# Rope attention on one core: every score for the maxima taken once, in the same order of work

## The chip, the cores and the metric

The kernel runs on one core of a Trainium2 chip. A core has a matrix engine (TensorE, PE in the rows; PEld is its loading of weights), a vector engine (VectorE, DVE), a scalar engine (ScalarE, ACT), GpSimd (POOL) and a queue of transfers (SyncE, SP), which run side by side and wait for one another through semaphores. Matmuls write to PSUM, eight banks of 512 float32 columns on 128 partitions. The metric is the time of one execution on the device in microseconds (us), lower is better.

## The reference, cut to what matters

Two layers of a transformer over 2048 tokens of 256 numbers: a rope attention of 16 heads, a routed feed forward, a decaying linear attention and a ternary feed forward. The change lies in the first alone:

```python
q = jnp.einsum('bsd,hkd->bhsk', x, wq.reshape(H, dk, D))      # H = 16, dk = 16, S = 2048
k = jnp.einsum('bsd,hkd->bhsk', x, wk.reshape(H, dk, D))
v = jnp.einsum('bsd,hkd->bhsk', x, wv.reshape(H, dk, D))
q = _apply_rope(q, sin, cos)
k = _apply_rope(k, sin, cos)
scores = jnp.einsum('bhqk,bhsk->bhqs', q, k) / jnp.sqrt(jnp.asarray(dk, x.dtype))
scores = jnp.where(causal, -jnp.inf, scores)
attn = jax.nn.softmax(scores, axis=-1)
out = jnp.einsum('bhqs,bhsv->bqhv', attn, v).reshape(B, S, H * dk)
```

## The kernel before, in words

The attention works in 16 steps: four groups of four heads, each over four chunks of 512 queries. Every score is computed twice. First for the **maxima** ("max"): a piece is 128 queries (partitions) against up to 512 keys for two heads, two matmuls that stand in two halves of the array and write two banks (`score_piece`). Two small matmuls for each head add the causal mask where the piece touches the diagonal (L1053), and VectorE reduces the two banks to a maximum per row (`reduce_piece`, L962). At a step's end the maxima are turned by four transposes ("shift", L1062), copied by ScalarE and sent as two extra rows beside the queries. Then come the scores again, now transposed and with the maximum subtracted ("exp", L1073, 128 keys by 512 queries, a pair for two heads); ScalarE takes their exponentials (L1019), GpSimd cuts off what lies above the diagonal, and TensorE multiplies them with the values ("values", L1091, in halves of 256 columns), which also gives the sums. At a step's end the result is turned back ("turn", L1101) and divided on VectorE.

TensorE, VectorE, ScalarE and GpSimd all follow one list of entries, which the program makes before it builds the kernel. `attention_order` searches with assumed costs for the order of the kinds of entry; `moves` says for each kind when it could begin, which of the seven banks it takes (the ones that come free first) and what it does to the engines' times. A last pass, `repeated`, then goes through the kinds in this order. For each "max" entry it looks at the time in which TensorE would wait for the next entry and at how much matmul work lay in the stretch just before (`WINDOW`, `DENSE`, `EARLY`), and gives the entry a number `again` from 0 to 4. The piece's pair of matmuls is then issued `again` times more, with the same operands and into the same banks, each overwriting the last; only the final pair signals VectorE (L1043). There are 320 pieces and 121 such repeats.

Waits: a piece waits for VectorE to have reduced what stood in its banks (`red`), a pair of scores for ScalarE to have read its banks (`exp`), values for the exponentials and, at the diagonal, for GpSimd. Before the first entry stand four matmuls that do no needed work (`WARM`).

Of the kernel before, what the change touches and what calls it, by code (L numbers as in the profile page):

```python
# [602 lines left out]
def pieces(cq):  # L603


    return [(t, p, pr, GN if p < cq else P * (t + 1))
            for t in range(GT) for p in range(cq + 1) for pr in range(HG // 2)]
# [4 lines left out]
MAXIMA = [(s, piece) for s, (_, cq) in enumerate(STEPS) for piece in pieces(cq)]  # L612
# [2 lines left out]

SWITCH, MASKS, SEEN, FREE, TURN, ROWS, CUT, LOAD = 0.09, 0.14, 0.3, 0.1, 0.45, (5.4, 3.6), 1.0, 30.0
SECOND_LOAD, PARTS = 70.0, 4.0
WINDOW, DENSE, EARLY = 3.4, (0.75, 0.62), 75.0
BEAM = 250
LIFT, PROJECT, NORM = 0.95, 3.6, 9.5  # L620
pair = lambda w: 0.012 + 0.437e-3 * w
# [5 lines left out]
def halves(b):  # L627

    return [HALF, WIDTHS[b] - HALF] if BLOCKS[b][1] and WIDTHS[b] > HALF else [WIDTHS[b]]
# [122 lines left out]
def promise(s):  # L752

    n = s.front // len(FRONT)
    left = FRONTS * len(FRONT) - s.front
    turns = 2 * len(STEPS) - s.shifted - s.turned
    ends = [s.pe + MAX_PE[s.m] + EXP_PE[s.e] + VALUES_PE[s.b] - (values_of(HALF) if s.half else 0.0)
            + turns * (TURN + 0.1) + left * 1.85 + 3.0,
            s.dve + MAX_DVE[s.m] + (len(STEPS) - s.turned) * 0.75 + left * 4.1 + 8.0,
            s.act + EXP_ACT[s.e] + (len(STEPS) - s.shifted) * 0.55 + (len(STEPS) - s.summed) * 0.5 + 6.0]  # L760
    late = max(s.pe, s.normed[FRONT_STEP[n]], s.front_at) + left * 6.0 \
        if n < FRONTS and FRONT_STEP[n] < len(s.normed) else 0.0
    return max(*ends, late) + 0.5 * sum(ends)


def attention_order():

    first = State(0.0, 3.0, 0.0, "", 0, 0, 0, 0, 0, 0, 0, 0, (0.0,) * 4 + (PARTS,) * (POOL - 4), (0.0,) * NB, (), (),
                  (), (), (), (), 0.0, None)
    beam = [first]  # L770
    for _ in range(len(MAXIMA) + 2 * len(BLOCKS) + sum(len(halves(b)) for b in range(len(BLOCKS)))
                   + 2 * len(STEPS) + FRONTS * len(FRONT)):
        best = {}
        for s in beam:
            for _, _, new in moves(s):
                place = new[3:8] + new[8:12]
                worth = promise(new)
                if place not in best or worth < best[place][0]:
                    best[place] = (worth, new)
        beam = [new for _, new in sorted(best.values(), key=lambda x: x[0])[:BEAM]]  # L780
    kinds, link = [], min(beam, key=lambda s: max(s.pe, s.dve, s.act)).order
    while link:
        link, entry = link
        if entry[0] != "sums":
            kinds.append("front" if entry[0] in FRONT else entry[0])
    return list(repeated(first, kinds[::-1]))


def repeated(s, kinds):


    streams = []
    step = lambda s, kind, again=0: next(m for m in moves(s, again) if m[0] == kind)
    for i, kind in enumerate(kinds):
        _, at, new = step(s, kind)
        if kind == "max":
            length = pair(MAXIMA[s.m][1][3])
            idle = step(new, kinds[i + 1])[1] - new.pe if i + 1 < len(kinds) else 0.0
            spare = int(min(idle, s.dve - new.pe - SEEN) / length)
            dense = sum(b - max(a, new.pe - WINDOW) for a, b in streams if b > new.pe - WINDOW)  # L800
            lacking = round((DENSE[at > EARLY] * WINDOW - dense - length) / length) if at > WINDOW else 0
            again = max(0, min(4, spare), min(2, lacking))
            _, at, new = step(s, kind, again)
        streams = streams[-20:] + [(at, new.pe)]
        s = new
    out = []
    link = s.order
    while link:
        link, entry = link
        out.append(entry)  # L810
    return out[::-1]


def rope_attention(nc, bank, x, v_all, attn, ident, stacks, feed, ins):
# [3 lines left out]

    steps = STEPS
    order = attention_order()  # L820
    with ExitStack() as c:
        sb = lambda n, s, dt=F32: c.enter_context(nc.sbuf_tensor(f"ra_{n}", s, dt))
# [1673 lines left out]
```

## Time and profile before

| | us |
|---|---|
| runs shown | 1470.86 median of 3, 1467.09 to 1483.21 |
| the profiled execution | 1479.27, span 1477.5 |
| TensorE busy | 1390.7 (94%) |
| VectorE busy | 944.0 (64%) |
| ScalarE busy | 749.7 (51%) |
| first and last reduction of maxima begin | 112.3 and 503.2 |
| last matmul of values begins | 543.1 |
| mean granted clock of TensorE | 0.975 |

The busy shares are means over stages with different limits, so a change to one stage is read there. A matmul counts as busy from its start to its modelled end, and pipelined matmuls overlap: a TensorE that shows as busy throughout may still have room. How close work stands is read from one start to the next. The granted clock is the share of TensorE's full 2.4 GHz; 0.50 is the lower level, 1.2 GHz, and a mean between the two is a slice in which it changed. Idle time is put ahead of an instruction together with what ended it.

### The profile page before, as it was taken

The numbers are of one execution on the slowest core, as the hardware profiler recorded it, in microseconds if no ns is written. First come the engines' busy times: TensorE is split into PE (matmuls) and PEld (weight loads), VectorE is DVE, ScalarE is ACT, GpSimd is POOL, SyncE is SP. The second block draws the span as 40 slices with busy tenths as digits, with TensorE's granted clock in tenths as the row PEclk, the third lists the DMA queues.
The fourth block names the chain that finished last, engine by engine and source line by source line (L and its number), as shares of the span: only waits on it lengthen the run. The fifth ranks groups of instructions, "written<-read, shape, count | busy, mean of one in ns | idle before, by whom it ended". The sixth has DMA issues, their size and how long they took to land. (4 is left out here: it accounts for less than half of the span.)

```text
span 1477.5 us, 27022 instructions
## 1 busy us (share of the span) xinstructions
PE 1390.7 (94%) x10502; PEld 1044.9 (71%) x10502; DVE 944.0 (64%) x1569; ACT 749.7 (51%) x1449; POOL 429.8 (29%) x380
## 2 busy tenths in 40 slices
PE   3789999999999989789999999999999999999998
PEld 1455444444444545558899998999899898999887
DVE  5789888978888667653535354453665747546564
ACT  1123578868778852334544545354453534433564
POOL 3200001011100111203625436063551625434343
PEclk8899999989999999989999999999999999999999
DMA  4144100201100001020000101001120110202000
GB/s 179 57 162 141 50 2 25 64 2 44 46 1 2 3 23 39 0 93 1 8 33 16 51 15 51 4 19 44 30 65 16 37 44 30 61 1 86 29 29 30
DMA packets 32403, 60.38 MB, mean 41 GB/s; under 512 B 6291, under 2 KB 16788, under 8 KB 30228
## 3 DMA queue, kind: packets, MB, share of 16 engines
q1 hardware_dynamic: 32276, 58.64, 12.1%
q8 instruction: 85, 1.39, 0.4%
q14 instruction: 42, 0.34, 0.1%
HBM read 42.63 MB, written 15.73 MB: 39 GB/s over the span
## 5 line engine op out<-in xcount | busy, mean ns | idle before, releaser
L962 DVE TENSOR_REDUCE ra_pm<-psum 128x2 f32<-128x1024 f32 (+3 forms) x320 | 325.1, 1061 | 53.2 <-PE psum L1043 28.3
L1019 ACT ACTIVATE ra_prob<-psum 128x512 f32<-128x512 f32 (+3 forms) x640 | 298.5, 538 | 100.1 <-PE psum L1073 94.6
L1091 PE MATMUL psum<-ra_prob,vg 128*32 128x256 f32 (+2 forms) x2176 | 166.2, 394 | 0.5 <-POOL ra_prob L942 0.5
L96 PE MATMUL psum<-h1h,ahead_wh 128*128 128x512 f32 x384 | 160.7, 418 | 5.4 <-PEq L72 4.8
L1043 PE MATMUL psum<-kst,qst 48*128 48x512 f32 (+3 forms) x882 | 155.0, 407 | 4.2 <-DVE ra_pm L962 3.1
L98 PE MATMUL psum<-h1h,ahead_wl 128*128 128x512 f32 x384 | 151.4, 394 | 0.0
L97 PE MATMUL psum<-h1l,ahead_wh 128*128 128x512 f32 x384 | 150.4, 392 | 0.0
L1073 PE MATMUL psum<-qst,kst 50*128 50x512 f32 (+3 forms) x640 | 130.2, 426 | 4.1 <-ACT ra_prob L1019 1.7
L1043 PEld LDWEIGHTS psum<-kst,qst 48*128 48x128 f32 x882 | 77.1, 187 | 76.0 <-DVE ra_pm L962 34.2
L2108 DVE TENSOR_TENSOR x<-x,psum 128x512 f32<-128x512 f32 x56 | 38.3, 686 | 130.8 <-PE psum L98 130.7
L2008 POOL TENSOR_TENSOR da_ssum<-da_ssum,fe_upd 128x512 f32<-128x512 f32 x64 | 84.8, 1324 | 125.6 <-ACT fe_upd L1761 125.6
L2011 POOL TENSOR_TENSOR da_ogl<-fe_xn,da_ogh 128x512 fp32r<-128x512 f32 x64 | 84.9, 1327 | 115.9 <-ACT da_ogh L1773 115.8
L1746 ACT ACTIVATE v_all<-psum 128x512 f32<-128x512 f32 x128 | 76.1, 598 | 74.1 <-PE psum L98 74.1
L942 POOL TENSOR_SCALAR_AFFINE_SELECT ra_prob<-ra_prob 128x512 f32<-128x512 f32 x64 | 41.9, 656 | 233.6 <-ACT ra_prob L1019 233.4
L1746 ACT ACTIVATE ahead_h<-psum 128x512 f32<-128x512 f32 x64 | 38.2, 597 | 129.5 <-PE psum L98 129.5
L1073 PEld LDWEIGHTS psum<-qst,kst 50*128 50x128 f32 x640 | 59.4, 187 | 58.9 <-ACT ra_prob L1019 44.2
L1880 PE MATMUL psum<-ahead_xn,attn 128*128 128x128 f32 x512 | 96.7, 276 | 2.3 <-DVE ahead_xn L2081 2.3
L1091 PEld LDWEIGHTS psum<-ra_prob,vg 128*32 128x32 f32 x2176 | 47.9, 108 | 64.8 <-ACT ra_prob L1019 31.0
L2099 DVE TENSOR_TENSOR fe_xn<-fe_aT,ahead_h 128x512 f32<-128x512 f32 x64 | 57.2, 893 | 56.9 <-ACT fe_aT L1757 27.2
L1746 ACT ACTIVATE attn<-psum 128x512 f32<-128x512 f32 x64 | 38.5, 601 | 107.9 <-PE psum L98 107.9
L1883 PE MATMUL psum<-da_qd,da_state 128*128 128x128 f32 x480 | 92.8, 275 | 0.0
L2072 DVE SCALAR_TENSOR_TENSOR da_state<-da_state,ahead_kbdec,psum 128x128 f32<-128x128 f32 x240 | 83.1, 346 | 8.2 <-PE psum L1866 1.9
(247 smaller groups left out, 3104.5 us busy)
## 6 DMA issues: line engine op xcount, KB each, us to landing
qk_parts<-part SPq DMA_DIRECT2D x16, 512.0 KB, 4.8
ahead_raw<-in_wpair SPq DMA_DIRECT2D x8, 1024.0 KB, 5.6
kst<-qk_parts SPq DMA_DIRECT2D x96, 64.0 KB, 2.3
qst<-qk_parts SPq DMA_DIRECT2D x96, 64.0 KB, 2.3
mod_wm<-in_wmod SPq DMA_DIRECT2D x2, 1536.0 KB, 7.8
ternary<-da_tout SPq DMA_DIRECT2D x24, 128.0 KB, 1.9
fe_wo<-in_wo SPq DMA_DIRECT2D x9, 256.0 KB, 3.0
x<-in_x SPq DMA_DIRECT2D x1, 2048.0 KB, 13.7
```

The source lines that it names most:

```text
L96: nc.tensor.matmul(out, a[0], b[0], start=start, stop=False)
L97: nc.tensor.matmul(out, a[0], b[1], start=False, stop=False)
L98: return nc.tensor.matmul(out, a[1], b[0], start=False, stop=stop)
L962: nc.vector.tensor_reduce(pm[:, s % 2, t, 2 * pr:2 * pr + 2, p], bank.whole[:, banks[0]:banks[0] + 2, 0:w], AX.X, ALU.max).then_inc(sem["r ...
L1019: nc.scalar.activation(prob[:, b % NB, h, off:GN], bank[entry[-1][h % 2]][:, off:GN], ACT.Exp, scale=float(DK) ** -0.5).then_inc(sem["exp" ...
L1043: last = nc.tensor.matmul(out[hh][:, 0:w], qst[on, gi % 2, pr, cq * GN + t * P:cq * GN + (t + 1) * P], kst[on, gi % 2, pr, p * GN:p * GN + ...
L1073: nc.tensor.matmul(out[hh][:, off:GN], kst[on, gi % 2, pr, kb * P:(kb + 1) * P], qst[on, gi % 2, pr, cq * GN + off:(cq + 1) * GN], start=T ...
L1091: last = nc.tensor.matmul(AV[h * VW:(h + 1) * VW, on], vg[:, gi % 2, kb, h, :], prob[:, b % NB, h, on], start=(kb == 0), stop=(kb == GT * ...
L1746: nc.scalar.activation(dst, src, f, scale=scale).then_inc(sem["evac"], 1)
L1880: last = nc.tensor.matmul(out, v[:, b, h * D1:(h + 1) * D1], smask[:, n % 2, t, :], start=True, stop=(b == 0))
L1883: last = nc.tensor.matmul(out, state[:, b, :], qd[:, b * P:(b + 1) * P], start=False, stop=True)
L2011: nc.gpsimd.tensor_tensor(ogs[1][:, h, cols(j)], og[:, n % 2, :], ogs[0][:, h, cols(j)].bitcast(F32), ALU.subtract).then_inc(sem["ogl"], 1)
```

## The change

The pass that chooses the repeats goes. The kinds of entry come in the same order as before, every piece has `again` at 0, and the banks are taken anew by `moves` on the way. The call inside `moves` that adds the repeats' time stays, with 0.

```diff
-    return list(repeated(first, kinds[::-1]))
-
-
-def repeated(s, kinds):
-
-
-    streams = []
-    step = lambda s, kind, again=0: next(m for m in moves(s, again) if m[0] == kind)
-    for i, kind in enumerate(kinds):
-        _, at, new = step(s, kind)
-        if kind == "max":
-            length = pair(MAXIMA[s.m][1][3])
-            idle = step(new, kinds[i + 1])[1] - new.pe if i + 1 < len(kinds) else 0.0
-            spare = int(min(idle, s.dve - new.pe - SEEN) / length)
-            dense = sum(b - max(a, new.pe - WINDOW) for a, b in streams if b > new.pe - WINDOW)
-            lacking = round((DENSE[at > EARLY] * WINDOW - dense - length) / length) if at > WINDOW else 0
-            again = max(0, min(4, spare), min(2, lacking))
-            _, at, new = step(s, kind, again)
-        streams = streams[-20:] + [(at, new.pe)]
-        s = new
+    return list(planned(first, kinds[::-1]))
+
+
+def planned(s, kinds):
+
+    for kind in kinds:
+        s = next(m for m in moves(s) if m[0] == kind)[2]
     out = []
     link = s.order
```

TensorE's instructions early in the attention, before, where maxima of the first two steps stand alone (`kst,qst` is a maximum's matmul, `mask,idm` the mask, `ra_mp` the turning of a step's maxima, the number of columns stands in the shape):

```order
L1043 MATMUL psum<-kst,qst 128x512 x6
L1053 MATMUL psum<-mask,idm 128x128 x4
L1043 MATMUL psum<-kst,qst 128x512 x16
L1043 MATMUL psum<-kst,qst 128x128 x10
L1053 MATMUL psum<-mask,idm 128x128 x4
L1062 MATMUL psum<-ident,ra_mp 8x128 x4
```

The same place with the change:

```order
L1029 MATMUL psum<-kst,qst 128x512 x2
L1039 MATMUL psum<-mask,idm 128x128 x4
L1029 MATMUL psum<-kst,qst 128x512 x4
L1029 MATMUL psum<-kst,qst 128x128 x2
L1039 MATMUL psum<-mask,idm 128x128 x4
L1048 MATMUL psum<-ident,ra_mp 8x128 x4
```

Nothing moved: four pieces took 16 pairs before and take four now.

TensorE a little later, before, where the first step is done and the second step's scores (`qst,kst`) begin, with the turning of the first step's result (`ra_sums`) between them:

```order
L1043 MATMUL psum<-kst,qst 128x512 x26
L1073 MATMUL psum<-qst,kst 128x512 x2
L1101 MATMUL psum<-ident,ra_sums 128x128 x4
L1073 MATMUL psum<-qst,kst 128x512 x4
L1043 MATMUL psum<-kst,qst 128x256 x6
L1053 MATMUL psum<-mask,idm 128x128 x4
```

The same place with the change:

```order
L1029 MATMUL psum<-kst,qst 128x512 x8
L1059 MATMUL psum<-qst,kst 128x512 x2
L1087 MATMUL psum<-ident,ra_sums 128x128 x4
L1059 MATMUL psum<-qst,kst 128x512 x4
L1029 MATMUL psum<-kst,qst 128x256 x2
L1039 MATMUL psum<-mask,idm 128x128 x4
```

Again the order is the same, with 13 pairs of maxima become four. On the other engines no row differs.

## Rows read from the trace of the kernel before

**Rows 1.** The page's costliest groups, columns: busy us, mean ns, idle before

```profile
L962 DVE TENSOR_REDUCE ra_pm<-psum 128x2 f32<-128x1024 f32 (+3 forms) x320 | 325.1, 1061 | 53.2 <-PE psum L1043 28.3
...
L1043 PE MATMUL psum<-kst,qst 48*128 48x512 f32 (+3 forms) x882 | 155.0, 407 | 4.2 <-DVE ra_pm L962 3.1
```

**Rows 2.** Stretches, columns: length, busy us by engine (count), TensorE clock, DMA

```profile
112.00:132.00 20.00, 18.65 (x214) 13.09 (x213) 18.21 (x22) 5.35 (x10) 1.06 (x3) 1.00 0.54 177
132.00:152.00 20.00, 18.00 (x176) 10.72 (x172) 17.82 (x20) 8.96 (x21) 2.32 (x5) 1.00 0.37 106
152.00:165.00 13.00, 12.77 (x128) 5.32 (x124) 11.81 (x13) 7.17 (x14) 1.47 (x3) 1.00 0.27 77
165.00:180.00 15.00, 14.30 (x142) 7.89 (x140) 13.26 (x14) 7.28 (x18) 1.49 (x3) 1.00 0.06 17
180.00:200.00 20.00, 19.92 (x210) 8.47 (x210) 19.39 (x19) 16.19 (x31) 0.64 (x1) 1.00 0.01 2
200.00:305.00 105.00, 104.33 (x1144) 50.35 (x1136) 91.36 (x104) 81.44 (x176) 14.52 (x29) 1.00 0.12 32
```

**Rows 3.** Timeline of TensorE, columns: start us, length us, what, idle before

```profile
116.85 0.29 PE L1053 MATMUL psum<-mask,idm 64*128 64x128 bf16 x4
116.94 2.94 PE L1043 MATMUL psum<-kst,qst 48*128 48x512 f32 x26
119.72 0.29 PE L1053 MATMUL psum<-mask,idm 64*128 64x128 bf16 x4
```

**Rows 4.** Timeline of VectorE, nine reductions of the early part

```profile
122.61 8.78 DVE L962 TENSOR_REDUCE ra_pm<-psum 128x2 f32<-128x1024 f32 x9 [0.41 <-PE psum L1043]
```

**Rows 5.** Slices of one microsecond, the first fall and its end

```profile
307.00:308.00 1.00, 0.67 (x11) 0.28 (x10) 1.00 (x2) 0.94 (x2) 0.20 (x1) 0.72 0.00 0
...
317.00:318.00 1.00, 1.00 (x16) 0.42 (x8) 0.47 (x1) 0.72 (x2) 0.00 (x0) 0.66 0.00 0
```

**Rows 6.** Timeline of TensorE around the first fall

```profile
305.31 0.50 PE L1073 MATMUL psum<-qst,kst 50*128 50x512 f32 x2 [0.23 <-issue]
305.61 0.76 PE L1043 MATMUL psum<-kst,qst 48*128 48x512 f32 x4
...
307.34 0.61 PE L1091 MATMUL psum<-ra_prob,vg 128*32 128x128 f32 x8 [0.33 <-POOL ra_prob L942]
307.88 1.02 PE L1062 MATMUL psum<-ident,ra_mp 128*8 128x128 f32 x4
```

**Rows 7.** The stretches at the half clock

```profile
308.00:317.60 9.60, 9.60 (x54) 4.29 (x52) 4.48 (x7) 5.31 (x11) 0.00 (x0) 0.50 0.01 3
409.90:416.40 6.50, 6.50 (x34) 2.51 (x30) 2.48 (x4) 3.67 (x8) 0.00 (x0) 0.50 0.01 3
```

**Rows 8.** Timeline of TensorE, one round at the full clock

```profile
192.67 0.50 PE L1043 MATMUL psum<-kst,qst 48*128 48x512 f32 x2
193.01 0.40 PE L1073 MATMUL psum<-qst,kst 50*128 50x512 f32 x2
193.34 0.64 PE L1091 MATMUL psum<-ra_prob,vg 128*32 128x256 f32 x8
193.91 0.51 PE L1043 MATMUL psum<-kst,qst 48*128 48x512 f32 x2
```

**Rows 9.** Timeline of TensorE, one round at the half clock

```profile
315.38 0.79 PE L1043 MATMUL psum<-kst,qst 48*128 48x512 f32 x2
315.97 0.63 PE L1073 MATMUL psum<-qst,kst 50*128 50x512 f32 x2
316.53 1.08 PE L1091 MATMUL psum<-ra_prob,vg 128*32 128x256 f32 x8
317.54 0.44 PE L1043 MATMUL psum<-kst,qst 48*128 48x256 f32 x2
```

**Rows 10.** VectorE's waits in 112 to 200 us, columns: total us, times, longest

```profile
DVE ra_pm L962 <- PE psum L1043: 5.5, 12, 0.9
DVE ra_pm L962 <- PE psum L1053: 1.9, 6, 0.7
```

More of the change, by code:

```diff
@@ L617 @@
 SECOND_LOAD, PARTS = 70.0, 4.0
-WINDOW, DENSE, EARLY = 3.4, (0.75, 0.62), 75.0
 BEAM = 250
```

## The prediction

> **What bounds the kernel now.** The change touches only the rope attention, 111.7 to 545 us of a span of 1477.5 us, so I read that stretch alone. First the costliest groups [rows 1]: there are 320 reductions on VectorE, and 882 matmuls of scores for the maxima, where 320 pieces of two matmuls need 640. The other 242 are 121 repeated pairs. Next the stages of the attention [rows 2]. Until 200 us VectorE is busy 90% of the time and more, except in 132 to 152 us (89%) and 165 to 180 us (88%); from 200 us on it is 87%, ScalarE 78%, and TensorE shows as busy throughout. So VectorE's reductions pace the early part, and from 152 us on three engines share the pace in an order of work that is fixed.
>
> A repeated pair of 512 columns costs TensorE little: 13 pairs start at 116.94 us and the next work starts at 119.72 us, 0.214 us a pair [rows 3]. In the same part a reduction takes about 1 us (nine in 8.78 us) [rows 4]. The repeats stand where TensorE would otherwise wait for VectorE to free a bank.
>
> Then the clock. It is at its full level, 2.4 GHz, over all of 112 to 305 us [rows 2] and twice, later, at its half level, 1.2 GHz. The first time it falls within the slice 307 to 308 us and is back within 317 to 318 us, by the means of these slices (0.72 and 0.66) after about 10.2 us [rows 5]; the second lasts at least the 6.5 us from 409.9 us [rows 7]. Ahead of the first fall TensorE never stood idle for more than 0.33 us, but its work was thin: single pairs of scores, then one part of values [rows 6]. What a fall costs is to be read from VectorE. In 308 to 317.6 us it was busy 4.48 us, in 409.9 to 416.4 us 2.48 us [rows 7]. At the rate of 200 to 305 us, 91.36 in 105, or 0.870 a microsecond [rows 2], it would have been 8.35 and 5.66. The missing 3.87 and 3.18 us are **4.4 and 3.7 us** of time at that rate: about half of the time at the half clock is lost. The pattern of the work agrees: one piece of maxima, one of scores and one half block of values take 1.24 us at the full clock (192.67 to 193.91 us) and 2.16 us at the half clock (315.38 to 317.54 us, whose last row is where the next piece begins) [rows 8, 9].
>
> **The change part by part.** I counted the entries of the order itself. 97 of the 121 repeats stand before 200 us: 75 of them before 152 us (39 of 512 columns, 7 of 384, 16 of 256, 13 of 128) and 22 after it; 24 stand later, most of them where a new step begins. No engine's work but TensorE's is changed. 100 entries of scores take another bank than before, since the planner sees a shorter TensorE, but only three of the order's 1730 waits on TensorE name another releaser by that. I cost this at nothing; at the longest wait in the rows of TensorE, 0.33 us [rows 6], it would be 1 us either way.
>
> *The time of the repeats themselves.* At 0.214 us for 512 columns, and less in proportion, the early ones are 15.7 us of TensorE, the late ones 2.4 us. They can only give back time in which VectorE waited for them: its idle time ahead of reductions in 112 to 200 us is 5.5 and 1.9 us, together 7.4 us [rows 10]. That is the upper end of the gain; the lower end is nothing, as these gaps also come where TensorE waits for ScalarE. I take half, **-3.7 us**.
>
> *The clock, 112 to 132 us.* Without repeats one pair of 0.214 us stands against a reduction of about 1 us [rows 3, 4]: far thinner than the work ahead of the fall at 307.7 us. I expect the clock to fall within this part. There it costs **nothing**: at the half clock a piece of 512 columns takes 0.59 us from its start to the next [rows 9], still well under VectorE's time for it, which is the cover. If reductions were faster than 0.6 us this would cost.
>
> *132 to 152 us, clock still low.* The order has here 13 pieces of maxima of 512 columns and 4 small ones, 6 of scores of 512 and 4 small ones, values worth five halves of 256 columns, and two groups of transposes. By the rows at the half clock (0.59, 0.56 and 1.01 us, and 1.02 us for four transposes [rows 6, 9]), small ones at half price and masks at 0.2 us, twice the 0.09 us of 116.85 us [rows 3], that is 7.7 + 1.2 + 3.4 + 1.0 + 5.1 + 2.0 + 1.2 = 21.6 us of TensorE in 20 us. **+1.5 us**; late next is VectorE, whose maxima stand behind this in the order.
>
> *152 to 165 us.* The same count (9 pieces, 7 of scores, values worth ten halves) gives 19.3 us at the half clock for 13 us. Were it low throughout, +6.3 us. But TensorE is then never idle, and in both falls of the trace the clock came back after some 7 and 10 us of such work [rows 5, 7]. So one fall's price at the rate seen: **+4 us**, between 3.7 and 4.4.
>
> *165 to 180 us.* 17 pairs go, and what stays is thin in two places (a new step's small pieces at 171 us, single pairs at 176 us). A second fall is more likely than not, and it reaches into the dense part behind it, 180 to 200 us, where VectorE has no slack (19.39 of 20 us [rows 2]): **+4 us**. The lower bound is nothing.
>
> *After 200 us.* The 24 late repeats stand at beginnings of steps, and the two falls of before stand at such places in spite of them. I keep those two, and add one: **+4 us**; bounds are -8 (none is left) and +12 (three more).
>
> Sum: -3.7 + 0 + 1.5 + 4 + 4 + 4 = **+9.8 us**. Against the profiled execution's own 1479.3 us this is 1489. That execution stands 8.4 us above the median of the three runs, 1470.9 us, to which the same sum gives 1480.7; I say **1480 us**.
>
> The Trainium skill, page "TensorE: Matmul & The Clock Gate", Part 1, has it that the low level is the default and that activity lifts it, which speaks against this change. The row above on 307.7 us agrees.
>
> **The rivals.** *The clock holds.* For it: the clock stays at the full level over 165 to 180 us [rows 2], though single pairs stand there beside few repeats, and VectorE's gaps may then close. Then only the gain is left: -3.7 to -7.4 us, 1463 to 1467 us; with one of the two late falls gone by chance, 1459. Against it: the fall at 307.7 us had more work before it than 112 to 132 us will have. Chance 0.20. The same page's section "HAM oscillation" tells of falls behind waits for data in which the engine does nothing; by that rule the clock would hold here, as no such wait stands in this part, and the time would be this rival's. The trace disagrees at 307.7 us, where the longest wait was 0.33 us.
>
> *The clock falls again and again: slower.* Mechanism: a late TensorE makes VectorE and ScalarE late, so that the next thin place is thinner, and the clock that came back does not stay. Place: 152 to 200 us and each beginning of a step after it. Price: by the same counts 165 to 180 us needs 18.3 us of TensorE at the half clock and 180 to 200 us needs 31.1, so all of 112 to 200 us would cost 1.5 + 6.3 + 3.3 + 11.1 = 22 us; two thirds to three quarters of it and one or two more late falls of 4 us, with no gain, give +19 to +24.5 us, 1490 to 1495 us. It decides from the fourth added fall on. For it: two falls in the trace with repeats in place. Against it: after 180 us the work is as dense as before. Chance 0.27.
>
> *The low clock lies only where it is free.* It falls at about 116 us and is back by 152 us, and the gain pays for the 1.5 us: 1468 to 1473 us. Chance 0.10. Against it: 132 to 152 us is barely full even at the half clock, and at 317 us the clock came back behind unbroken work.
>
> **How the numbers follow.** Forecast (two early falls that cost, one late): 0.43, own range 1473 to 1487. Clock holds 0.20, free 0.10, again and again 0.27. The measurement tells 1% from no change, 14.7 us: faster is below 1456, slower above 1485.6. Faster needs the clock to hold and both late falls to go, and more: 0.07. Slower: the rival of repeated falls, 0.27, and the upper end of the forecast, 0.03: 0.30. Within 1%: 0.63. The range leaves out the lower tenth of the first rival and the upper part of the slow one: 1463 to 1496.
>
> **What would show it.** The granted clock in the slices of 112 to 200 us: at 0.50 from before 125 us to about 160 us, and again once before 195 us. VectorE's busy share in 112 to 132 us unchanged (0.91), in 152 to 165 us down from 0.91 to 0.65 or so. The last reduction of maxima 8 to 12 us later than before. 640 matmuls on the line of the maxima's scores. I am wrong if the clock stays at 2.4 GHz in 112 to 132 us, if it is low in 152 to 165 us without VectorE's share falling, or if the stages after 545 us take another time than before.

## The result, and the profile after

Three runs of the changed kernel took 1489.8, 1494.3 and 1498.6 us, median **1494.3 us**, against 1470.9 us before: ratio 1.0153, 95% interval 1.0098 to 1.0209. That is not the whole of it. In the experiments the changed kernel was run 24 times more, and all 27 runs lie between 1470.1 and 1501.0 us with a median of **1484.3 us**, 13.4 us or 0.9% above the kernel before. The kernel before took 1466 to 1486 us in those calls, with medians of 1470.3 to 1471.9. Ratios below leave out runs that lie over 1.5% above their kernel's fastest, and as this kernel's own times are spread that widely, medians of all its runs stand beside them. The 27 runs come from three calls, with medians of 1494.3 (3 runs), 1486.0 (12) and 1478.4 us (12).

The page after, first the busy time of the engines, then the clock's strip and two of the costliest groups (the rows that answer to [rows 1]):

```profile
PE 1406.0 (94%) x10260; PEld 1040.9 (70%) x10260; DVE 943.6 (63%) x1569; ACT 749.2 (50%) x1449; POOL 430.8 (29%) x380
...
PEclk8896659987999999989999999999999999999999
...
L948 DVE TENSOR_REDUCE ra_pm<-psum 128x2 f32<-128x1024 f32 (+3 forms) x320 | 325.6, 1060 | 75.9 <-PE psum L1029 40.4
...
L1029 PE MATMUL psum<-kst,qst 48*128 48x512 f32 (+3 forms) x640 | 147.9, 477 | 6.7 <-DVE ra_pm L948 5.4
```

There are 640 matmuls for the maxima where there were 882. Nothing else is fewer, and VectorE's reductions are as long as before. Its idle time ahead of them is 75.9 us, where it was 53.2 us. The strip shows 6, 6, 5 and, further on, 7 in slices that read 9 before. Next the stretches at the half clock, and one at the full clock. The columns are length, busy time by engine (PE, PEld, DVE, ACT, POOL), granted clock and transfers:

```profile
115.00:135.40 20.40, 17.70 (x94) 8.15 (x92) 17.39 (x20) 6.32 (x12) 1.70 (x4) 0.50 0.51 167
...
145.80:162.80 17.00, 16.24 (x90) 7.00 (x88) 12.19 (x14) 10.58 (x21) 0.64 (x1) 0.50 0.26 77
...
176.40:220.80 44.40, 44.03 (x266) 16.80 (x264) 26.72 (x26) 21.98 (x43) 1.76 (x5) 0.50 0.00 1
220.80:326.60 105.80, 104.20 (x1117) 49.50 (x1116) 92.31 (x104) 82.72 (x179) 14.51 (x29) 1.00 0.12 32
326.60:354.00 27.40, 27.40 (x170) 11.35 (x171) 15.17 (x18) 14.37 (x28) 0.42 (x2) 0.50 0.01 2
```

The clock is at 0.50 four times: 115.0 to 135.5 us, 145.7 to 162.8, 176.4 to 220.8 and 326.6 to 354.0 us, together 109 us of the attention, against 17 us before. In the longest stretch VectorE was busy 26.72 us; at its rate between 220.8 and 326.6 us (92.31 in 105.8, or 0.872) it would have been 38.7. Two of the stages of [rows 2], for which the prediction named VectorE's share:

```profile
112.00:132.00 20.00, 16.91 (x108) 8.72 (x108) 18.14 (x22) 5.67 (x10) 1.52 (x4) 0.58 0.59 187
...
152.00:165.00 13.00, 12.68 (x86) 4.88 (x78) 8.50 (x9) 6.64 (x14) 1.27 (x2) 0.58 0.22 65
```

In the first it is 0.91, as before. In the second it is 0.65, where it was 0.91. VectorE's waits in 112 to 200 us (total us, times, longest), which answer to [rows 10]:

```profile
DVE ra_pm L948 <- PE psum L1029: 11.5, 14, 2.2
DVE ra_pm L948 <- PE psum L1039: 5.0, 7, 1.5
```

5.5 and 1.9 us have become 11.5 and 5.0. No gain from the repeats' time shows here; the waits grew. A round of the dense part, at the half clock, 31 us after it fell:

```profile
207.07 0.79 PE L1029 MATMUL psum<-kst,qst 48*128 48x512 f32 x2
207.67 0.63 PE L1059 MATMUL psum<-qst,kst 50*128 50x512 f32 x2
208.22 1.08 PE L1077 MATMUL psum<-ra_prob,vg 128*32 128x256 f32 x8
209.23 0.79 PE L1029 MATMUL psum<-kst,qst 48*128 48x512 f32 x2
```

From 207.07 to 209.23 us is 2.16 us, the round of [rows 9], where the full clock takes 1.24 us [rows 8]. The profile shows TensorE idle nowhere in it, and the clock still does not rise. The reductions of maxima (count, shortest, median and longest ns, first and last start):

```profile
L948 DVE TENSOR_REDUCE ra_pm<-psum x320: 412/1215/1228, 111.4 to 524.8; 128x2 f32<-128x1024 f32 x112, 128x2 f32<-128x256 f32 x16, 128x2 f32<-128x512 f32 x16, 128x2 f32<-128x768 f32 x16
```

The last starts at 524.8 us; before it was 503.2 us. So 21.6 us were lost by then, but the span is only 15.1 us longer. The other 6.5 us were regained behind it, in code that did not change. The updates of `x` in the decay layer, of the kernel before and then after:

```profile
L2108 DVE TENSOR_TENSOR x<-x,psum x56: 655/687/690, 837.5 to 1373.2; 128x512 f32<-128x512 f32 x56
```

```profile
L2094 DVE TENSOR_TENSOR x<-x,psum x56: 654/687/689, 859.2 to 1389.9; 128x512 f32<-128x512 f32 x56
```

That layer lasts 535.7 us in the one and 530.7 us in the other, 5 us that none of the change's work touches. The changed kernel's two other traces have 532.8 and 530.7 us there, and those of the experiments lie between 529.7 and 534.4, so most of this is a spread between executions.

### The profile page after: what moved, and what is told of

Same layout as the page of the kernel before. It is cut to its first block and busy times, and to the rows that moved or that the text cites. A ratio compares the mean times of both kernels' runs of the same rounds, so it can differ in the third digit from the quotient of the medians.

```text
span 1492.6 us, 26538 instructions
## 1 busy us (share of the span) xinstructions
PE 1406.0 (94%) x10260; PEld 1040.9 (70%) x10260; DVE 943.6 (63%) x1569; ACT 749.2 (50%) x1449; POOL 430.8 (29%) x380
## 5 line engine op out<-in xcount | busy, mean ns | idle before, releaser
L948 DVE TENSOR_REDUCE ra_pm<-psum 128x2 f32<-128x1024 f32 (+3 forms) x320 | 325.6, 1060 | 75.9 <-PE psum L1029 40.4
L1077 PE MATMUL psum<-ra_prob,vg 128*32 128x256 f32 (+2 forms) x2176 | 179.3, 420 | 0.5 <-POOL ra_prob L928 0.5
L1029 PE MATMUL psum<-kst,qst 48*128 48x512 f32 (+3 forms) x640 | 147.9, 477 | 6.7 <-DVE ra_pm L948 5.4
L1059 PE MATMUL psum<-qst,kst 50*128 50x512 f32 (+3 forms) x640 | 141.6, 461 | 5.8 <-ACT ra_prob L1005 2.8
L1029 PEld LDWEIGHTS psum<-kst,qst 48*128 48x128 f32 x640 | 66.9, 208 | 84.9 <-DVE ra_pm L948 43.0
L1059 PEld LDWEIGHTS psum<-qst,kst 50*128 50x128 f32 x640 | 64.3, 202 | 67.2 <-ACT ra_prob L1005 50.4
L2085 DVE TENSOR_TENSOR fe_xn<-fe_aT,ahead_h 128x512 f32<-128x512 f32 x64 | 60.2, 941 | 60.5 <-ACT fe_aT L1743 27.2
L2046 DVE TENSOR_SCALAR da_ktok<-psum,ahead_kbdec 128x512 f32<-128x512 f32 x64 | 47.9, 748 | 66.6 <-PE psum L1830 66.6
```

The costliest lines, as they stand in the source:

```text
L948: nc.vector.tensor_reduce(pm[:, s % 2, t, 2 * pr:2 * pr + 2, p], bank.whole[:, banks[0]:banks[0] + 2, 0:w], AX.X, ALU.max).then_inc(sem["r ...
L1029: last = nc.tensor.matmul(out[hh][:, 0:w], qst[on, gi % 2, pr, cq * GN + t * P:cq * GN + (t + 1) * P], kst[on, gi % 2, pr, p * GN:p * GN + ...
L1059: nc.tensor.matmul(out[hh][:, off:GN], kst[on, gi % 2, pr, kb * P:(kb + 1) * P], qst[on, gi % 2, pr, cq * GN + off:(cq + 1) * GN], start=T ...
L1077: last = nc.tensor.matmul(AV[h * VW:(h + 1) * VW, on], vg[:, gi % 2, kb, h, :], prob[:, b % NB, h, on], start=(kb == 0), stop=(kb == GT * ...
```

## The experiments

Each kernel is the kernel before, or the changed one, with a line or two edited. Half-clock time of a run is worked out as 2 x (1 - mean granted clock) x span, over the whole kernel. The runs were made in three calls, each on a chip of its own, and the kernel before ran in each (medians 1471.1, 1471.9 and 1470.3 us).

| kernel | runs | median us | lowest to highest | median half-clock time, us |
|---|---|---|---|---|
| before, in the first and last call | 46 | 1470.7 | 1466.3 to 1486.0 | 62 |
| changed, all | 27 | 1484.3 | 1470.1 to 1501.0 | 142 |
| no repeats, old banks, both calls | 22 | 1479.8 | 1470.2 to 1490.0 | 121 |
| 97 early repeats only | 10 | 1472.2 | 1466.4 to 1477.1 | 66 |
| 24 late repeats only | 8 | 1479.0 | 1475.8 to 1496.3 | 117 |
| 18 repeats only (165 to 180 us) | 9 | 1480.1 | 1470.8 to 1501.4 | 124 |
| none of the first 53 | 10 | 1474.3 | 1472.7 to 1496.0 | 87 |
| 41 more late | 10 | 1477.0 | 1475.1 to 1478.4 | 59 |
| other matmuls in place of repeats | 4 | 1509.6 | 1507.9 to 1510.6 | 116 |
| changed, with a burst of 12 repeats | 6 | 1488.4 | 1475.8 to 1500.0 | 134 |
| changed, with thicker rounds | 6 | 1492.8 | 1480.6 to 1507.2 | 145 |

**No repeats, old banks.** Every entry keeps the banks it had. An entry of a piece is `e`, its number of repeats is `e[3]`, and `n` counts the entries of all kinds:

```diff
-    return list(repeated(first, kinds[::-1]))
+    whole = repeated(first, kinds[::-1])
+    return [(*e[:3], e[3] if False else 0, e[4]) if e[0] == "max" else e for n, e in enumerate(whole)]
```

> No repeats, but every entry keeps the banks that it had before the change; so against the changed kernel only the 100 reassigned banks are undone. Theory (the clock): the same long stretches at the half clock, 1487 to 1500 us. Rival (the banks): if the reassigned banks made the waits, the time returns to 1471 +- 7 us and the clock is at the full level through 180 to 220 us.

Measured: median 1479.3 us of ten, 1.0052 (1.0024 to 1.0081). Its stretches at the half clock:

```profile
114.80:135.20 20.40, 17.71 (x96) 8.11 (x95) 17.39 (x20) 6.33 (x12) 1.70 (x4) 0.50 0.53 167
145.50:162.50 17.00, 16.23 (x90) 6.99 (x88) 12.20 (x14) 10.62 (x21) 0.64 (x1) 0.50 0.27 77
176.20:193.20 17.00, 16.14 (x92) 6.14 (x90) 11.14 (x11) 9.70 (x19) 0.05 (x1) 0.50 0.00 1
```

Two are those of the changed kernel within 0.3 us. The third ends 27 us sooner, within the same rounds (the rows of TensorE at that place):

```profile
190.27 1.08 PE L1092 MATMUL psum<-ra_prob,vg 128*32 128x256 f32 x8
191.28 0.79 PE L1074 MATMUL psum<-qst,kst 50*128 50x512 f32 x2
191.87 0.63 PE L1044 MATMUL psum<-kst,qst 48*128 48x512 f32 x2
192.43 1.02 PE L1092 MATMUL psum<-ra_prob,vg 128*32 128x256 f32 x8
193.38 0.50 PE L1074 MATMUL psum<-qst,kst 50*128 50x512 f32 x2
193.72 0.40 PE L1044 MATMUL psum<-kst,qst 48*128 48x512 f32 x2
194.04 0.64 PE L1092 MATMUL psum<-ra_prob,vg 128*32 128x256 f32 x8
194.61 0.50 PE L1074 MATMUL psum<-qst,kst 50*128 50x512 f32 x2
```

From 190.27 us (values) to the next values at 192.43 us are 2.16 us; after 193.38 us the spacings are 0.34, 0.32 and 0.57 us, together 1.23 us. The time is neither the theory's (1487 us and more) nor the rival's (1478 us at most). Either the banks decided where the stretch ended, or chance did; the last call was made to tell.

**97 early repeats only**, and **24 late repeats only**. The same edit, with `e[3] if n < 165 else 0` and `e[3] if n >= 165 else 0`.

> The 97 repeats before 200 us stay, the 24 later ones go; banks as before. Theory: no half clock before 300 us, and one or two falls after it, of which one may be long: 1471 to 1485 us, the difference of the half clock's time after 300 us times 0.45. Rival (the late repeats matter most): 1485 us or more with the full clock until 300 us.

> Only the 24 repeats after 200 us stay, the 97 early ones go. Theory: three stretches at the half clock before 225 us as in the changed kernel, together some 70 us, and short ones later: 1482 to 1492 us. Rival: if the early part is free, 1471 +- 5 us.

Measured: the early ones alone 1472.2 us, 1.0001 (0.9981 to 1.0022), the late ones alone 1479.0 us, 1.008 (1.004 to 1.012), with the three early stretches of 20, 17 and 17 us. The time of the early ones is within the theory's range. That of the late ones is below it, as the early stretches last 55 us and not some 70. So the loss is undone by the early repeats, and the late ones are worth nothing that can be measured. With the early ones alone the attention showed no half clock until 537 us:

```profile
112.00:200.00 88.00, 83.66 (x854) 45.20 (x850) 80.74 (x84) 45.86 (x95) 7.15 (x16) 1.00 0.27 78
200.00:305.00 105.00, 103.64 (x1112) 49.20 (x1108) 91.44 (x104) 82.00 (x179) 14.78 (x32) 1.00 0.12 32
305.00:500.00 195.00, 191.19 (x2038) 88.52 (x2038) 162.95 (x175) 160.26 (x335) 19.78 (x40) 1.00 0.07 18
```

```profile
L963 DVE TENSOR_REDUCE ra_pm<-psum x320: 412/1215/1228, 110.8 to 493.3; 128x2 f32<-128x1024 f32 x112, 128x2 f32<-128x256 f32 x16, 128x2 f32<-128x512 f32 x16, 128x2 f32<-128x768 f32 x16
```

**41 more late repeats.** The program's aim for the later part is raised. The second number of `DENSE` goes from 0.62 to 0.75, and nothing else is edited.

> The kernel before with a higher aim for the later part (0.75 in place of 0.62): 162 repeats, 41 more, nearly all of them after 200 us. Theory: no half clock in the attention; what is saved against the kernel before is its two falls where it has them (8 us) less the time of the 41 pairs where TensorE is short (up to 41 x 0.2 = 8 us): 1465 to 1473 us. Rival (TensorE's time is what counts late): 1474 us or more, with the clock full.

Measured: 1477.0 us, 1.0032 (1.0013 to 1.0052). The rival's time, with a clock that is full in the whole attention:

```profile
112.00:200.00 88.00, 83.67 (x848) 45.09 (x850) 80.97 (x84) 45.71 (x94) 6.98 (x15) 1.00 0.26 78
200.00:305.00 105.00, 103.13 (x1120) 50.48 (x1120) 88.11 (x101) 80.36 (x173) 13.88 (x28) 1.00 0.12 32
305.00:500.00 195.00, 191.86 (x2062) 92.24 (x2060) 164.83 (x177) 154.59 (x326) 20.43 (x41) 1.00 0.07 18
```

```profile
L962 DVE TENSOR_REDUCE ra_pm<-psum x320: 414/1216/1229, 111.4 to 501.5; 128x2 f32<-128x1024 f32 x112, 128x2 f32<-128x256 f32 x16, 128x2 f32<-128x512 f32 x16, 128x2 f32<-128x768 f32 x16
```

This trace and the one with early repeats alone both ran without half clock up to there, and differ by 65 late repeats (and by the banks of 231 entries, which the planner takes anew). From the first reduction to the last they take 390.1 and 382.5 us, 7.6 us or 0.12 us a repeat. At 0.214 us for 512 columns [rows 3], and less in proportion, the 65 are 8.0 us of TensorE. So late repeats are paid nearly in full: TensorE has no room for them there. What they buy is a narrow spread: 3.3 us from lowest to highest in ten runs, against 10.7 us.

**Other matmuls in place of the repeats.**

```diff
-                    for n in range(again + 1):
+                    for n in range(again):
+                        nc.tensor.matmul(out[0][:, 0:w // 4], ident[:], ident[:, 0:w // 4], start=True, stop=True)
+                    for n in range(again, again + 1):
```

> Each repeated pair of scores is replaced by one float32 matmul of the identity with a quarter of the pair's columns, into the piece's first bank, which the true pair then overwrites; as long at the full clock (128 columns in four passes, about 0.21 us), other operands, another form. Theory (work of any form keeps the clock up): clock as in the kernel before, 1465 to 1483 us. Rival (it is repeats of scores as such, their loads of weights or their banks, that matter): half clock early as in the changed kernel, 1487 us or more.

Measured: 1509.6 us, 1.0259 (1.0228 to 1.029), the rival's time. The half clock began at 114.3 us and lasted until 158.7 us:

```profile
112.00:132.00 20.00, 20.00 (x111) 14.86 (x107) 9.26 (x12) 1.86 (x2) 0.42 (x2) 0.56 0.36 124
132.00:158.60 26.60, 26.34 (x116) 17.05 (x116) 12.30 (x12) 4.47 (x10) 1.28 (x2) 0.50 0.18 45
158.60:200.00 41.40, 39.26 (x344) 21.86 (x342) 34.47 (x36) 16.88 (x37) 4.03 (x9) 1.00 0.26 75
```

```profile
110.64 1.08 PE L1041 MATMUL psum<-ident 128*128 128x32 f32 x8
111.64 0.33 PE L1045 MATMUL psum<-kst,qst 48*128 48x128 f32 x2
...
121.63 1.65 PE L1041 MATMUL psum<-ident 128*128 128x128 f32 x6
123.20 0.79 PE L1045 MATMUL psum<-kst,qst 48*128 48x512 f32 x2
```

The theory's expectation failed. The profile shows TensorE busy without a gap in 112 to 132 us, and also from the first piece at 110.25 us to the fall at 114.3 us, and the clock fell all the same. The test is not clean, for three reasons. These matmuls were longer than I had reckoned (three, as six records, take 1.57 us at the half clock; four of 32 columns, as eight records, take 1.00 us at the full clock). They made VectorE late, 9.26 us busy in 20. And their operand is mostly zeros. What it shows is that a TensorE without gaps in the profile does not by itself hold the clock. Which property of the score pairs does was not told apart. Nor is the whole loss of 38 us a price of the clock: the half-clock time, 116 us, is below the changed kernel's 142 us.

**None of the first 53 repeats**, `e[3] if n >= 29 else 0`.

> The 53 repeats before 133 us go, the other 68 stay. Theory: the clock is at half from about 114 us to 136 us, under the cover of the reductions, and this is free: 1468 to 1474 us. Rival: the stretch goes on into 140 to 165 us, since the repeats behind it are then more work for a slow TensorE, and costs 5 us or more: 1476 us or above.

Measured: 1474.3 us, 1.0014 (0.9994 to 1.0035). The first stretch at the half clock, and 152 to 165 us:

```profile
117.00:137.40 20.40, 17.87 (x102) 8.36 (x102) 17.36 (x21) 6.33 (x12) 1.86 (x5) 0.50 0.46 147
...
152.00:165.00 13.00, 12.02 (x112) 5.46 (x112) 11.86 (x12) 8.19 (x16) 1.27 (x2) 1.00 0.28 85
```

The 20 us are there (117.0 to 137.5 us), VectorE is busy 17.36 of 20.4 us in them, 0.85 (in the trace of the kernel before it is 18.85 us in this window), and the clock then stays full until 407 us. This is the theory's case, with a cost too small for ten runs to tell. One run in ten took 1496 us.

**18 repeats only**, `e[3] if 88 <= n < 120 else 0`.

> Of the 121 repeats only the 18 that stood in 165 to 180 us are kept, banks as before the change. Theory: the two early stretches at the half clock stay (some 37 us, before 165 us), the third, at 176 us, is gone; at 0.45 us lost for a microsecond of 17 it is 7 to 8 us faster than without repeats: 1469 to 1474 us. Rival (each fall is as dear): the first two together cost more than the third, so that 1475 us or more remain.

Measured: 1480.1 us of nine, 1470.8 to 1501.4, ratio 1.0026 (0.9999 to 1.0053). The theory expected the second stretch to end as before. In the trace it did not:

```profile
119.90:136.90 17.00, 14.97 (x81) 6.91 (x83) 14.02 (x16) 6.32 (x12) 1.27 (x2) 0.50 0.37 111
147.20:198.30 51.10, 50.20 (x292) 23.69 (x292) 32.19 (x33) 19.87 (x42) 2.96 (x6) 0.50 0.13 39
```

It went on to 198.3 us, through the repeats that were kept. The median is the rival's, but the trace, of a run of 1489.6 us, shows neither case. A run's time again goes with its clock: the fastest two have 0.965 and 0.967, the slowest 0.944. Kept repeats in this stretch, four pairs of one piece:

```profile
176.69 2.07 PE L1044 MATMUL psum<-kst,qst 48*128 48x512 f32 x8
178.69 1.08 PE L1092 MATMUL psum<-ra_prob,vg 128*32 128x256 f32 x8
```

Four pairs in 2.00 us are 0.50 us a pair at the half clock, where a single pair in the rounds stands 0.60 us from the next work (207.07 to 207.67 us in the rows of the changed kernel). So a round in which the profile shows no idle time still has some room, and is not the densest work that TensorE can do.

**The changed kernel again**, by itself, and later beside the old banks on one chip.

> The changed kernel itself, more often. So far its three times are 1490 to 1499 us, while the kernel without repeats but with the old banks gave 1475 to 1490 us in ten runs. Theory (chance: the half clock after 176 us ends early or late by run, 17 or 44 us): many runs at 1475 to 1482 us, some above 1488 us, median below 1485. Rival (the reassigned banks make it): all or nearly all runs at 1488 us or more.

> The changed kernel, beside the next run on the same chip, to tell whether the reassigned banks matter. Theory (a shift of tenths of a microsecond decides whether the half clock after 176 us ends at 193 or at 220 us, and the new banks make such a shift): most runs above 1483 us, as 11 of the 15 so far. Rival (chance by run alone): as many long ones here as with the old banks.

> No repeats, with the banks of before. Theory: most runs at 1475 to 1483 us, at most 3 of 12 above, as 1 of 10 so far. Rival (chance by run alone): a median within 3 us of the changed kernel's in this call.

Measured: 1486.0 us by itself (12 runs), then, in the last call, 1478.4 us beside 1480.6 us with the old banks (12 each), ratios 1.0073 (1.0039 to 1.0108), 1.0065 (1.0026 to 1.0104) and 1.0055 (1.0021 to 1.009). By itself the kernel's median is 1 us above the theory's limit, and the rival (nearly all runs at 1488 us or more) did not come: only 5 of 12 are there. In the pair 5 of 12 runs lie above 1483 us with the new banks and 2 of 12 with the old ones. So "most runs above 1483 us" failed, and the medians are 2.2 us apart, the means 0.6 us with the other sign. The pair shows no effect of the banks, but with runs spread over 20 us it could not show one of a few microseconds. Over all calls 16 of 27 runs with the new banks and 3 of 22 with the old ones are above 1483 us, and as 15 of the 27 come from calls in which the old banks did not run, this does not settle it either.

One program gives very different stretches. The profiled execution of the kernel by itself, of 1501.0 us, has 20, 17, 44, 27 and 3 us at the half clock in the attention, and its last reduction starts at 525.9 us.

The one of the last call, of the same program, with a span of 1469.4 us:

```profile
114.60:135.00 20.40, 17.82 (x94) 8.23 (x92) 17.39 (x20) 6.33 (x12) 1.70 (x4) 0.50 0.52 163
145.30:169.10 23.80, 23.11 (x133) 9.32 (x131) 17.39 (x19) 11.62 (x23) 1.69 (x4) 0.50 0.31 80
179.40:186.20 6.80, 6.73 (x38) 2.51 (x34) 4.72 (x6) 4.27 (x9) 0.00 (x0) 0.50 0.01 2
```

Its last reduction starts at 500.3 us, 2.9 us before that of the kernel before in its trace, with 51 us of half clock against 17. After 186.2 us this trace has no half clock until 544 us.

**A burst of 12 repeats**, `12 if n == 128 else 0`, and **one repeat in each piece of the rounds**, `1 if 114 <= n < 165 else 0`, both in the changed kernel.

> The changed kernel with 12 repeats of one piece at about 187 us, in the middle of the rounds that ran at the half clock until 220 us; 12 x 0.43 = 5.2 us of TensorE at the half clock. Theory (the rounds keep the half clock by themselves, and thicker work lifts it): the clock is back by about 195 us in every run; 27 us of half clock less at 0.45, less 5 us: median 1478 to 1483 us, and nothing above 1495 for this stretch. Rival (the end does not depend on the work): 5 us slower than the changed kernel, 1490 us or more.

> The changed kernel with one repeat of each of the 22 pieces between 175 and 220 us; 22 x 0.2 = 4 us of TensorE at the full clock. Theory (thicker rounds cannot stay at the half clock): the third stretch ends by 195 us in every run: 1478 to 1484 us. Rival (TensorE at the half clock is full anyway, so more work only makes it later): 22 x 0.43 = 9 us more than the changed kernel where it stays low, 1495 us or more.

Measured: the burst 1488.4 us of six, 1.0122 (1.0063 to 1.0181); thicker rounds 1492.8 us of six, 1.0103 (1.0036 to 1.017), beside 1478.4 us of the changed kernel in the same call. (The latter adds 19 repeats; the expectation says 22.) Both medians are above their theories. The burst told nothing in its trace, as the clock had come back before it:

```profile
174.80:185.00 10.20, 9.68 (x54) 3.87 (x52) 7.28 (x7) 6.52 (x15) 0.64 (x1) 0.50 0.01 2
```

```profile
189.12 3.14 PE L1030 MATMUL psum<-kst,qst 48*128 48x512 f32 x26
```

Its slowest run, 1500.0 us at a mean clock of 0.945, is against the theory that nothing would lie above 1495. With thicker rounds the trace is of a run of 1506.4 us. The half clock lasted 31 us from 147 us, mostly ahead of the added repeats, then 14 us in the thickened rounds, and in a later place, which the edit does not touch, 51 us:

```profile
147.30:178.00 30.70, 30.04 (x170) 11.83 (x170) 21.17 (x23) 13.24 (x27) 2.32 (x5) 0.50 0.24 64
184.90:198.50 13.60, 13.60 (x76) 6.27 (x76) 7.97 (x8) 6.42 (x12) 0.00 (x0) 0.50 0.01 1
420.40:471.60 51.20, 51.20 (x296) 19.28 (x296) 29.62 (x31) 25.79 (x49) 0.20 (x1) 0.50 0.00 1
```

So neither test made the kernel faster. The thickened rounds were left after 14 us, which lies among the 7, 17 and 44 us without repeats there, so one trace cannot tell whether the repeats shortened anything. A long stretch can stand far behind the early part.

## Why the prediction was right, and where not

The time of the three runs, 1494.3 us, lies in the range, 1.7 us inside its upper end, and is the time of the rival "again and again", which had the chance 0.27; that it is inside is in part luck. This time is also above the 1485.6 us that the prediction called slower (chance 0.30). The median of 27, 1484.3 us, is within 1% of the kernel before (chance 0.63), 4.3 us above the forecast and within the forecast's own range. The mechanism is shown: the clock falls where the repeats went, and putting the early repeats back undoes it. Step by step:

- *The clock falls in 112 to 132 us and this is free.* Right. It fell at 115.0 us, and VectorE's share of the part stayed at 0.91. Over the whole 20.4 us of the stretch VectorE was busy 17.39 us, 1.5 us less than before in the same window, so the cost is one or two microseconds. With only the first 53 repeats gone the time was not told from no change.
- *132 to 165 us, +1.5 and +4, less 3.7 of gain.* Right in size, not in form. At the end of the third step's maxima, 167.2 us, the changed kernel was 2.6 us behind the kernel before (164.5 us), where the terms make 1.8, and VectorE's share in 152 to 165 us was the 0.65 that was named. But the clock did not stay low: it came back at 135.5 us and fell again at 145.7 us. The gain of 3.7 us was seen nowhere by itself; the waits of VectorE grew from 7.4 to 16.5 us.
- *165 to 180 us, a second costly fall, +4.* The fall came (176.4 us); **the size is the step that missed**. I gave it at most the 10 us that the two falls before had lasted. It lasted 44 us in two traces of the changed kernel and 7 us in the third, and 17 us in both traces with the old banks. Between the ends of the third and fourth steps' maxima the trace after lost 14.7 us, the trace with old banks 5.0 us.
- *After 200 us, one more fall of 4 us, the two of before kept.* The net size is right by luck. From the end of the fourth step's maxima (17.4 us behind) to the last reduction (21.6 us behind) 4.2 us were lost. But there was one fall of 27 us, a loss of 10.0 us by VectorE's 15.17 us in 27.4, and neither of the old two, which had cost 8.1 us. Another trace of the changed kernel has no half clock from 186 to 544 us.
- *The reassigned banks cost nothing.* Not contradicted by the pair of 12 runs each, and not shown to within a few microseconds.
- *Half of the half clock's time is lost.* Somewhat less. Over the 27 runs of the changed kernel the time rises by 0.40 us for each microsecond of half clock (correlation 0.98), over the 46 of the kernel before by 0.38.

Two of the signs that the prediction named came out otherwise: the last reduction came 21.6 us later and not 8 to 12, and the stages behind 545 us took 6.5 us less than before, which the spread of the decay layer explains in the main.

The changed kernel has 81 us more of half clock in the median, which at 0.39 is 31 us, and is only 13.4 us slower. So 18 us of it is free or is paid by the repeats' time; the two were not told apart. The first two stretches, 37 us, would be 14 us at that price, and the third step's maxima ended only 2.6 us late. The first was covered by the reductions. The second was not (VectorE was busy 12.19 of 17.0 us), but part of it was made up in 165 to 180 us, where VectorE was busy 14.55 of 15 us and 13.26 before.

Of the rivals, "the clock holds" is refuted: the clock fell at 115.0 us, and in the rows of TensorE from 110.8 us up to there no wait is longer than 0.30 us. "Again and again" described the three runs' time, and the clock that came back at 135.5 and 162.8 us did fall again within 14 us. But its price was to come from many falls, and there were four, one fewer than the forecast has; they were longer. Whether a late TensorE makes the next place thinner was not tested. What cost most was that the clock stayed low in the dense rounds themselves, with TensorE busy in 44.03 of 44.4 us. What I took from the two old falls, that unbroken work brings the clock back within 10 us, is what the runs refuted. The Trainium skill, "TensorE: Matmul & The Clock Gate", Part 1, has it that activity lifts the clock. That had the right sign for the change, but rows like those of 207 us show activity without a gap and no rise.

Open is what ends a stretch at the half clock. The same rounds were left after 17 us in one trace and after 44 us in another. The two tests with more work in the rounds did not settle it, and I have no run that does.

## What to carry to other kernels

Work that computes nothing can be worth its time on TensorE if it stands where another engine sets the pace and the clock would fall. Put it where the work first becomes denser, since a fall ahead of that under another engine's cover cost at most a few microseconds here, and leave it out where TensorE itself is short: here 0.12 us a repeat, close to its own length, was paid for no gain in the median. When a kernel lives near the point where the clock falls, three runs do not give its time: compare runs by their mean clock, and price a change by the half clock's time.

## What the runs showed of the hardware

- The half clock, 1.2 GHz, held for 44 us in the changed kernel (TensorE busy 44.03 us of them), for 51 us with 18 repeats (50.20 of 51.1 us) and for 51 us with thicker rounds (51.20 of 51.2 us). The changed kernel left it after 7 us in another execution. I had expected some 10 us.
- The early stretches began within some 5 us of the same place in the kernels without early repeats. In four traces the falls are at 114.6 to 115.0, 145.3 to 145.7 and 176.1 to 176.5 us. The second trace with the old banks has 119.9, 147.2 and 177.9 us, and the third of the changed kernel 114.5, 145.2 and 179.4 us. How long the third lasted varied far more: 7, 17 or 44 us.
- Float32 matmuls with the identity, issued in the repeats' places, did not hold the clock (half from 114.3 to 158.7 us, 106 records of them up to there), where the repeated score pairs had kept it up. Why is open.
